# A recommendation kernel: ten gathers for each group of samples, written from ScalarE's queue

## The edit

A group now has ten gathers of its own. The list of its 39 x 32 rows (one more field fills it up) is split so that partition l holds rows 10 l to 10 l + 9, and the rows stand in `gath` as they stand in `xs_d`, so that a partition is written as one run of 1280 bytes. Four DMAs write a group: lanes 0 to 111, 112 to 123, the last part lane, and 80 lanes again behind the plane. SyncE writes groups 0 and 1; ScalarE's queue writes group k+2 after its copies for iteration k. ScalarE copies the transposed hidden layer ahead of placing `xh`, and TensorE transposes `xh` after the first three products and the hidden transposes.

```diff
-    XROWS = TURN + F
+    XROWS = F + TURN + 5
...
-    def written(k):
-
-        return 16 * sum(WRITES[k % NX:k + 1:NX])
+    LANES, REST = F * G // RUN, F * G % RUN * D
+    WHOLE = LANES // 16 * 16
+    AGAIN = -(-TURN * G // RUN // 16) * 16
+    GATHER, WRITE = 16 * RUN, 16 * 4
+
+    def written(k):
+
+        return WRITE * (k // NX + 1)
...
+        def write_rows(engine, k):
+
+            engine.wait_ge(s_gath[k % NG], GATHER * (k // NG + 1))
+            lanes = xs_d[k, :, :].rearrange("f c -> (f c)").rearrange("(l c) -> l c", c=RUN * D)
+            rows = gath[:, k % NG, :, :].rearrange("p j d -> p (j d)")
+            for l0, l1 in [(0, WHOLE), (WHOLE, LANES)]:
+                engine.dma_start(lanes[l0:l1, :], rows[l0:l1, :]).then_inc(s_x[k % NX], 16)
+            engine.dma_start(lanes[LANES:LANES + 1, 0:REST], rows[LANES:LANES + 1, 0:REST]).then_inc(s_x[k % NX], 16)
+            again = bass.AP(xs_d.tensor, (k * XROWS + F) * COLS, [[RUN * D, AGAIN], [1, RUN * D]])
+            engine.dma_start(again, rows[0:AGAIN, :]).then_inc(s_x[k % NX], 16)
...
-            for b in range(NB):
-                if b >= NG:
-                    k = last_granule(b - NG)
-                    pool.wait_ge(s_x[k % NX], written(k))
+            for k in range(NK):
+                if k >= NG:
+                    pool.wait_ge(s_x[(k - NG) % NX], written(k - NG))
                 for j in range(RUN):
                     pool.indirect_dma_start(
...
-                for b in range(batches_ahead(k - 1), batches_ahead(k)):
-                    write_units(b)
-
+                if k < 2:
+                    write_rows(sp, k)
                 sp.wait_ge(s_x[k % NX], written(k))
...
                 if k > 0:
                     copy_hidden(k - 1)
+                    copy_hiddenT(k - 1)
                 if k < NK:
                     place_x(k)
                 if k > 0:
-                    copy_hiddenT(k - 1)
                     copy_pg(k - 1)
+                if k + 2 < NK:
+                    write_rows(act, k + 2)
                 behind(k)
...
                 if k < NK:
-                    transpose_x(k)
                     if k == 0:
                         pe.wait_ge(s_const, 1)
                     main(k, (0, 1, 2))
                 if k > 0:
                     transpose_hidden(k - 1)
                 if k < NK:
+                    transpose_x(k)
                     main(k, (3, 4))
...
-    run, lanes = 16, 128
-    padded_fields = 40
+    granule, lanes = 32, 128
...
-    idx = ids[:, field_of].reshape(batch // run, run, padded_fields).transpose(0, 2, 1).reshape(-1, lanes, run).transpose(1, 2, 0)
-    base = np.tile(starts[field_of], batch // run).reshape(-1, lanes).T
+    flat = np.arange((fields + 1) * granule).reshape(lanes, -1)
+    field, sample = (flat // granule) % fields, flat % granule
+    idx = ids.reshape(-1, granule, fields)[:, sample, field].transpose(1, 0, 2)
+    base = starts[field]
```

More of the change, by code:

```diff
@@ L33, in build @@
     TILES = 2 * TH
[L34 to L37, removed]
+    RUN = ids.shape[2]
     PL = len(SHIFTS)
@@ L52, in build @@
     NG, NX, NO = 4, 4, 2
[L54 to L77, removed]
-    for b in range(NB):
-        for k, _, row0, row1, _ in unit_runs(b):
-            again0, again1 = rewritten(row0, row1)
-            WRITES[k] += 1 + (again0 < again1)
+    LANES, REST = F * G // RUN, F * G % RUN * D
+    WHOLE = LANES // 16 * 16
+    AGAIN = -(-TURN * G // RUN // 16) * 16
+    GATHER, WRITE = 16 * RUN, 16 * 4
     def written(k):
-        return 16 * sum(WRITES[k % NX:k + 1:NX])
+        return WRITE * (k // NX + 1)
     xs_d = nc.dram_tensor("xs_d", (NK, XROWS, COLS), FP32, kind="Internal").ap()
@@ L97, in sem @@
             return ctx.enter_context(nc.semaphore(name))
-        ids_sb = sb("ids_sb", [P, RUN, NB], I32)
-        base_sb = sb("base_sb", [P, NB], I32)
+        ids_sb = sb("ids_sb", [P, NK, RUN], I32)
+        base_sb = sb("base_sb", [P, RUN], I32)
         ident_f = sb("ident_f", [P, P])
@@ L171, in _ @@
             pool.wait_ge(s_idx, 1)
-            for b in range(NB):
-                if b >= NG:
-                    k = last_granule(b - NG)
-                    pool.wait_ge(s_x[k % NX], written(k))
+            for k in range(NK):
+                if k >= NG:
+                    pool.wait_ge(s_x[(k - NG) % NX], written(k - NG))
                 for j in range(RUN):
                     pool.indirect_dma_start(
-                        out=gath[:, b % NG, j, :], out_offset=None, in_=table,
-                        in_offset=bass.IndirectOffsetOnAxis(ap=ids_sb[:, j, b:b + 1], axis=0)).then_inc(s_gath[b % NG], 16)
+                        out=gath[:, k % NG, j, :], out_offset=None, in_=table,
+                        in_offset=bass.IndirectOffsetOnAxis(ap=ids_sb[:, k, j:j + 1], axis=0)).then_inc(s_gath[k % NG], 16)
         @block.sync
@@ L220, in _ @@
             dve.wait_ge(s_ids, 32)
-            nc.vector.tensor_tensor(ids_sb[:, :, :], ids_sb[:, :, :], base_sb[:, :].unsqueeze(1).to_broadcast([P, RUN, NB]),
+            nc.vector.tensor_tensor(ids_sb[:, :, :], ids_sb[:, :, :], base_sb[:, :].unsqueeze(1).to_broadcast([P, NK, RUN]),
                                     ALU.add).then_inc(s_idx, 1)
@@ L559 @@
     starts = np.cumsum([0] + [t.shape[0] for t in tables])
-    field_of = np.arange(padded_fields) % fields
-    idx = ids[:, field_of].reshape(batch // run, run, padded_fields).transpose(0, 2, 1).reshape(-1, lanes, run).transpose(1, 2, 0)
-    base = np.tile(starts[field_of], batch // run).reshape(-1, lanes).T
+    flat = np.arange((fields + 1) * granule).reshape(lanes, -1)
+    field, sample = (flat // granule) % fields, flat % granule
+    idx = ids.reshape(-1, granule, fields)[:, sample, field].transpose(1, 0, 2)
+    base = starts[field]
     arrays = {
```

## What the kernel has to compute

```python
e = jnp.stack([tbl_0[ids[:, 0]], ..., tbl_38[ids[:, 38]]], axis=1)
def _cin_layer(h0, h, W):
    Wr = W.reshape(F0, Fi, K)
    return jnp.einsum('bid,bjd,ijk->bkd', h0, h, Wr)
conv1 = _cin_layer(e, e, W1)
hidden1, final1 = conv1[:, :64, :], conv1[:, 64:, :]
conv2 = _cin_layer(e, hidden1, W2)
z = jnp.sum(jnp.concatenate([final1, conv2], axis=1), axis=2)
h = jnp.concatenate([z, dense_ctx], axis=1)
h = jnp.maximum(h @ W_top1 + b_top1, 0.0)
h = jnp.maximum(h @ W_top2 + b_top2, 0.0)
y = h @ W_top3
```

## The kernel as it stood

| | before |
|---|---|
| device time, median of 3 | 519.37 us (518.92 to 521.36) |
| the profiled execution's own time | 521.81 us |
| its span in the profile | 520.0 us |
| TensorE matmul busy | 418.3 us (80%) |
| VectorE busy | 291.2 us (56%) |
| ScalarE busy | 286.9 us (55%) |
| GpSimd busy | 316.8 us (61%) |
| DMA | 99.12 MB, mean 191 GB/s |
| chain that ended last, largest shares | GpSimd 45%, TensorE 31%, issue 14%, DMA 5% |

### Profiler output for the unedited kernel

How to read it: one execution, slowest core, us unless ns; L and a number is a source line. 1 busy time by engine, 2 the same in 40 slices (tenths; PEclk the granted TensorE clock), 3 DMA queues, 4 the chain that set the end, 5 groups by cost and what they waited for, 6 DMA issues and landing times.

```text
span 520.0 us, 7082 instructions
## 1 busy us (share of the span) xinstructions
PE 418.3 (80%) x2304; PEld 223.2 (43%) x2304; DVE 291.2 (56%) x454; ACT 286.9 (55%) x915; POOL 316.8 (61%) x324
## 2 busy tenths in 40 slices
PE   0005293589797499799999998989999999999967
PEld 0001031234343155355555454545555656565546
DVE  3306516276674785667775756676667575666000
ACT  0002053438387277466676775766777566666652
POOL 4777777777777777777777777777777720000000
PEclk9999676879799699799999999999999999999989
DMA  8364754888876887888878868887788688850000
GB/s 234 73 172 115 207 143 120 221 237 218 220 232 177 244 262 189 232 242 232 257 214 229 237 196 224 245 242 242 204 217 257 172 252 250 230 183 1 1 1 0
DMA packets 41387, 99.12 MB, mean 191 GB/s; under 512 B 9979, under 2 KB 15589, under 8 KB 41222
## 3 DMA queue, kind: packets, MB, share of 16 engines
q1 hardware_dynamic: 29458, 89.85, 59.0%
q0 software_dynamic: 10240, 5.26, 6.8%
q10 hardware_dynamic: 1652, 3.56, 2.6%
HBM read 90.77 MB, written 7.87 MB: 190 GB/s over the span
## 4 chain that ended last, share of the span: by engine, by line
POOL 45%; PE 31%; issue 14%; DMA 5%; ACT 2%; SPq 1%; DVE 0%; ACTq 0%
POOL gath L177 45%; PE bank_H L361 14%; PE bank_C L361 10%; PE bank_G L361 5%; DMA xh<-xs_d 3%; DMA gath<-in_table,ids_sb 1%; PE bank_T L368 1%; ACT gq L260 1%; SPq L209 1%; PE bank_X L376 1%; DMA base_sb<-in_base 1%; ACT pq L260 1%; ACT top L260 0%; SPq L195 0%; SPq L199 0%
## 5 line engine op out<-in xcount | busy, mean ns | idle before, releaser
L237 DVE TENSOR_TENSOR z<-op 117x512 f32<-117x512 f32 x448 | 280.9, 695 | 179.9 <-DMA op<-xs_d 122.3
L177 POOL DMA_INDIRECT gath<-in_table,ids_sb x320 | 316.6, 989 | 102.2 <-issue 97.2
L361 PE MATMUL bank_H<-z,w1s 117*64 117x512 f32 x896 | 228.9, 642 | 0.0
L260 ACT ACTIVATE pq<-bank_G 64x240 f32<-64x240 f32 (+1 forms) x192 | 64.5, 336 | 68.2 <-PE bank_G L361 62.2
L361 PEld LDWEIGHTS bank_H<-z,w1s 117*64 117x64 f32 x896 | 59.1, 144 | 98.0 <-issue 77.0
L376 PE MATMUL bank_X<-ident_f,xh 78*128 78x78 f32 x128 | 16.8, 260 | 92.2 <-DMA xh<-xs_d 92.2
L361 PEld LDWEIGHTS bank_G<-xblk,hx 128*103 128x103 f32 x512 | 67.2, 168 | 52.5 <-issue 46.2
L361 PE MATMUL bank_G<-xblk,hx 128*103 128x156 f32 x512 | 83.6, 306 | 1.6 <-ACT gq L260 0.9
L260 ACT ACTIVATE gq<-bank_G 39x156 f32<-39x156 f32 (+5 forms) x288 | 80.3, 279 | 3.3
L260 ACT ACTIVATE xblk<-bank_X 32x156 f32<-32x156 f32 x256 | 74.3, 290 | 2.2
L260 ACT ACTIVATE hx<-bank_X 128x156 f32<-128x156 f32 x64 | 19.3, 302 | 80.6 <-PE bank_X L376 77.6
(11 more groups left out here) (19 smaller groups left out, 66.0 us busy)
## 6 DMA issues: line engine op xcount, KB each, us to landing
op<-xs_d SPq DMA_DIRECT2D x160, 468.0 KB
gath<-in_table,ids_sb POOLq DMA_INDIRECT x320
xh<-xs_d SPq DMA_DIRECT2D x32, 156.0 KB
xs_d<-gath SPq DMA_DIRECT2D x48, 80.0 KB
xs_d<-gath SPq DMA_DIRECT2D x56, 40.0 KB
w2f<-in_w ACTq DMA_DIRECT2D x1, 1280.0 KB, 9.7
wt_sb<-in_wt ACTq DMA_DIRECT2D x1, 512.0 KB, 11.6
xs_d<-gath SPq DMA_DIRECT2D x8, 64.0 KB
```

The lines of the kernel that those rows point to most:

```text
L177: pool.indirect_dma_start(out=gath[:, b % NG, j, :], out_offset=None, in_=table, in_offset=bass.IndirectOffsetOnAxis(ap=ids_sb[:, j, b:b + ...
L237: nc.vector.tensor_tensor(z[:, n, cols], op[:, k % NO, a, cols], op[:, k % NO, b, cols], ALU.mult).then_inc(s_z, 1)
L260: return nc.scalar.activation(dst, src, ACT.Copy)
L361: return nc.tensor.matmul(dst, lhsT, rhs, start=first, stop=last)
```

## Expected

Gathers were to bound the first nine groups and TensorE the rest: 35 us start, group 9 at 151, group 21 at about 319, then about 176 more, giving 495 us, 480 to 514 in eight cases of ten.

## Measured

Slower: a run takes 4.9% more time than it did.

| | before | changed |
|---|---|---|
| device time, median of 4 runs | 520.37 us | 546.36 us (542.32 to 548.77) |
| ratio to before, 95% interval | | 1.0492 (1.042 to 1.0565) |
| span of the profiled execution | 520.0 us | 544.9 us |
| TensorE matmul busy | 418.3 us | 439.3 us |
| GpSimd busy | 316.8 us | 324.4 us |

A forecast was written before the change was run, and what follows sets the result against it.

The forecast's parts named there:

- the number and cost of the gathers stay as they are: GpSimd: 320 gathers at 0.989 us, about 1.29 us with issue gap, some 412 us in all, unchanged.
- TensorE starts at about 35 us: TensorE's start: group 0 needs ten gathers instead of sixteen, 7.7 us less, and xh is wanted only after three products.
- the first nine groups go at the gathers' pace: Groups without convolution pieces: 12.9 us each after the start at 35 us, so group 9 begins at 151 us.
- TensorE is the limit at 13.96: From group 9: twelve groups at 13.96 us each put group 21 at about 319 us instead of 344.
- the sum: Whole kernel: start 35 us, gather-paced groups to 151, TensorE-paced groups to about 319, then about 176 more: 495 us.
- one group's time to land: ScalarE's late writes: write and loads of group k+2 start when TensorE is nearly through with group k.
- the case given 6 chances in 100: Slower kernel through the write loop: 17.7 us a group, 35 + 31 x 17.7 + 36 = 620 us; slower had 0.06.
- 35.5 us for two groups: Write loop in the slower case: two groups' time if write, loads and first product keep 23.4 us; 17.7 each.
- The 23.4 us: Kernel before: time from a landed gather to group 21's products, assumed kept by write, loads and first product.

## Review

### Why the prediction was wrong

The main cause of the slowdown is when the writes start. In the changed kernel ScalarE issues the write of group k+2 behind its last copy of iteration k, so the write, the loads that wait for it, the second half of that group on TensorE and ScalarE's copies form a loop over two groups. One turn in the trace takes 1.2 us for the copies and the issue of the write, 6.8 until it has landed, 4.2 to issue five loads, 11.0 until `xh` has landed and 6.8 on TensorE: 30 us for two groups, 15.3 us a group over three turns, where the kernel before went at the gathers' 12.9 us and later at TensorE's 14. With the same writes issued from ScalarE's queue one group earlier the kernel took 503.39 us instead of 546.36; with them on SyncE's queue but at the same late moment, 548.07; on SyncE's queue right behind the loads of the group two before, 501.09. The moment explains the loss, and the queue, the 1280-byte runs and the new order don't. TensorE's busy time, 439.3 us against 418.3 before, goes with the late writes as well: with the same order and early writes it was 419.7 and 415.8 us.

- Step: the number and cost of the gathers stay as they are. Right, nearly: 1.013 us each against 0.989.
- Step: TensorE starts at about 35 us, because the first group needs ten gathers instead of sixteen and `xh` comes later in the order. Right: the first product ran at 32.8 us, where the first transpose stood at 45.4.
- Step: the first nine groups go at the gathers' pace, 12.9 us each, and from there TensorE is the limit at 13.96. This is the step that failed: the sum gave the wait for a late write nothing. The loop set the pace, 15.4 us a group from group 0 to group 25, which came into the chain at 418.2 us instead of 395.4 as before. GpSimd waited 26.0 us for writes, so the gathers were ahead.
- Step: a late write leaves write and loads "one group's time to land". The mechanism was seen, and named as the way to a slower kernel at 17.7 us a group, 620 us in all. What failed was not holding it against the sum: write, issues and the landing of `xh` take 22 us after ScalarE's copies, which is more than a group, and so the case given 6 chances in 100 was the one that came.
- Step: the price of that slower case, 35.5 us for two groups: 23.4 us as seen before from a landed gather to a group's first products, and 12.1 us that the sum doesn't name. The 23.4 us came out, at 23.2 from ScalarE's copies to the landing of `xh`, but by luck. In the kernel before, that stretch held no landing of a write, since group 21's rows had been written with the batch ahead; in its chain SyncE's last issue of a write (L199) is followed at once by the first load (L209), and `xh` then took 16.1 us:

```profile
323.06 0.34 SPq L199
...
323.46 0.02 SPq L207
...
323.51 0.83 SPq L209
```

In the changed kernel 6.8 us of it are the write and `xh` takes 11.0. The other 12.1 us were too much: TensorE takes the first three products before `xh`, so only half a group, 6.8 us, stands in the loop, and two groups took 30.5 us. And the price was put on all 31 groups: from group 25 on, TensorE's own work with the convolution's pieces takes 14 to 17 us a group, the chain stays on TensorE, and the last stretch, 90.3 us from group 25 to group 31, is close to the 88.6 us of before.
- The forecast of 495 us was that of a kernel whose writes start early enough. Such a kernel took 501 to 503 us, but that it came so near is partly luck. Group 9 began at 164 us there instead of the 151 of the forecast, and the twelve groups behind it took 13.2 us each instead of 13.96, since the gathers stayed on the chain until 344 to 354 us rather than for nine groups; the two errors nearly cancel.

The Trainium skill, "DMA: Bandwidth & Descriptors", section "Issuing engines are not separate DMA queues", says that DMAs started by different engines share the same DMA engines, and that spreading them saves only the time of issue. This case agrees: at the same late moment the kernel took 546.36 us with the writes on ScalarE's queue and 548.07 us with them on SyncE's. The same page, section "Rules for kernel authors", asks to issue a DMA early and wait for it late. The runs here agree, with 43 us between writes two and three groups early on ScalarE.

The Trainium skill, "Perfetto Trace Analysis", section "DMA Optimizations", holds transfers under 2 KB to be costly each. No cost of that kind decided here: with 21973 packets under 2 KB where there had been 15589, the kernel with early writes was still 3 to 4% faster than the one before.

What stays open: how much of the 501 to 503 us is owed to ten gathers a group and how much to the order on TensorE. With the orders of before put back in the changed kernel it took 559.83 us, a ratio of 1.0644 against 1.0492, but the intervals overlap and there `xh` closes the loop, so that is no measure of the order's worth without the loop. And the write's landing was taken from the traces, 2.8 to 10.6 us; why it varies was not tried.

### What to carry to other kernels

Moving a transfer to another engine's program moves its start to where that engine is in its order: 546.36 us against 501.09 and 503.39 here. Follow the transfer until what it feeds comes back to that engine, add up the turn in landed times, and divide by the groups it spans: 30 us over two groups was more than the pace of the kernel, and with the write three groups ahead it no longer showed. A write in the queue of the loads that depend on it needed a whole group between the two as well.

### What was not expected of the hardware

A write of 256 KB into HBM, counted from the last of its four issues, took 2.8 us to land in the changed kernel's first turn and 6.2 to 8.7 us in the later turns of its chain, beside loads; with the orders of before it took 3.3 to 5.5 us. Issued by SyncE one group early, behind 2.5 MB of loads, it mostly landed in 8 to 10 us. With the issue of six loads and its own that made 16 us a group, and the kernel took 548.35 us, while the same queue two groups early took 501.09.
